# Cluster stage: where the unit vectors are turned to rows, on which engine they are copied out, and where a constant is waited for

### Which function is being tuned?

```python
def _ln_c(v, eps=1e-06):
    m = jnp.mean(v, axis=1, keepdims=True)
    s = jnp.var(v, axis=1, keepdims=True)
    return (v - m) / jnp.sqrt(s + eps)

def _L3_conv_ref(feature, ...):
    xn = l2norm(feature, axis=1)                       # unit vectors
    sa = jax.nn.softmax(conv2d(xn, conv_up_w, conv_up_b, 1), axis=1)
    sa_flat = sa.reshape(N, K, H * W)
    x_flat = xn.reshape(N, C, H * W)
    up = jnp.einsum('nkl,ncl->nkc', sa_flat, x_flat) - jnp.sum(sa_flat, axis=-1)[:, :, None] * centroids[None]
    up = l2norm(l2norm(up, axis=2).reshape(N, K * C), axis=1)
    up = up @ upfc_w.T + upfc_b
    ...
    return jax.nn.relu(conv2d(h, t2_w, t2_b, 0))

x = x + _L3_conv_ref(_ln_c(x), ...)
```

### Which lines change?

Each chunk is turned by TensorE within the norm's loop, two chunks behind the current one, into two banks (6 and 7) instead of four; the last two are turned behind the loop. VectorE instead of ScalarE copies the rows out of PSUM, three chunks behind in its own loop and the last three after it. ScalarE's wait for the constant (`c6.ones`) stands at the exponential that reads it instead of ahead of the first square.

```diff
@@ norm_pe
                 if s != 6:
                     variance_pe(pe, s, i)
+                elif i >= 2:
+                    rows6_pe(pe, i - 2)
@@ rows6_pe
             pe.wait_ge(c6.unit, i + 1)
-            if i >= 4:
-                pe.wait_ge(cv[6].rows_sb, i - 3)
+            if i >= 2:
+                pe.wait_ge(cv[6].rows_sb, i - 1)
             for t in range(TPC):
                 at = i * CH + t * TILE
-                mm = nc.tensor.transpose(ps[(2, 3, 6, 7)[i % 4]][:, t * TILE:(t + 1) * TILE], cv[6].compact[:, at:at + TILE], ident[:])
+                mm = nc.tensor.transpose(ps[6 + i % 2][:, t * TILE:(t + 1) * TILE], cv[6].compact[:, at:at + TILE], ident[:])
@@ norm6_act
             def length_exp(i):
                 nr = silu[:, i % 2]
                 act.wait_ge(c6.len_log, i + 1)
+                act.wait_ge(c6.ones, 1)
                 nc.scalar.activation(nr, nr, ACT.Exp, scale=-0.5, bias=c6.raised[:, 0:1]).then_inc(c6.len_ready, 1)
 
             nc.scalar.preload_act_table_set(LN_EXP)
-            act.wait_ge(c6.ones, 1)
             square_act(act, 6, 0)
@@ norm6_dve
+            def unit(i):
+                dve.wait_ge(c6.len_ready, i + 1)
+                nc.vector.tensor_tensor(chunk(v6.compact, i), ps[i % 4][:], silu[:, i % 2], ALU.mult).then_inc(c6.unit, 1)
+
+            def rows_out(i):
+                dve.wait_ge(v6.rows_ready, i + 1)
+                nc.vector.tensor_copy(c6.rows[i][:, :, 0:C], ps[6 + i % 2][:].rearrange("p (t c) -> p t c", t=TPC)).then_inc(v6.rows_sb, 1)
+
             for i in range(NCH):
                 if i:
                     norm_mult(dve, 6, i - 1)
                 longer(i)
                 if i:
-                    dve.wait_ge(c6.len_ready, i)
-                    nc.vector.tensor_tensor(chunk(v6.compact, i - 1), ps[(i - 1) % 4][:], silu[:, (i - 1) % 2], ALU.mult).then_inc(c6.unit, 1)
+                    unit(i - 1)
+                if i >= 3:
+                    rows_out(i - 3)
             norm_mult(dve, 6, NCH - 1)
-            dve.wait_ge(c6.len_ready, NCH)
-            nc.vector.tensor_tensor(chunk(v6.compact, NCH - 1), ps[(NCH - 1) % 4][:], silu[:, (NCH - 1) % 2], ALU.mult).then_inc(c6.unit, 1)
+            unit(NCH - 1)
+            for i in range(NCH - 3, NCH):
+                rows_out(i)
@@ vlad_pe
             norm_done(pe, 6)
-            pe.wait_ge(c6.unit, NCH)
-
-            for i in range(NCH):
-                rows6_pe(pe, i)
+            rows6_pe(pe, NCH - 2)
+            rows6_pe(pe, NCH - 1)
             pe.wait_ge(v6.filled, NCH)
@@ vlad_act
-            for i in range(NCH):
-                act.wait_ge(v6.rows_ready, i + 1)
-                nc.scalar.copy(c6.rows[i][:, :, 0:C], ps[(2, 3, 6, 7)[i % 4]][:].rearrange("p (t c) -> p t c", t=TPC)).then_inc(v6.rows_sb, 1)
```

### Where does the old version spend its time?

How to read it: one execution, slowest core, us unless ns; L and a number is a source line. 1 busy time by engine, 2 the same in 40 slices (tenths; PEclk the granted TensorE clock), 3 DMA queues, 4 the chain that set the end, 5 groups by cost and what they waited for, 6 DMA issues and landing times. The chain is left out here.

```text
span 1465.5 us, 19423 instructions
## 1 busy us (share of the span) xinstructions
PE 1136.0 (78%) x5427; PEld 742.8 (51%) x5427; DVE 823.5 (56%) x1982; ACT 725.2 (49%) x1555; POOL 595.1 (41%) x605
## 2 busy tenths in 40 slices
PE   7466667655574999977589988699996886899993
PEld 2354455444443877653345535355552445576662
DVE  2797776778757322227668845555566227443333
ACT  5454433333354444437344466666667255455453
POOL 4777777777501777761000000100001000677773
PEclk9688777866676999998789999799999897899996
DMA  7778778769602111127498600020001102111115
GB/s 212 221 231 279 233 242 277 225 208 293 188 8 61 53 49 51 50 76 210 129 170 166 128 1 0 25 92 0 1 1 72 58 1 58 44 50 51 52 49 176
DMA packets 118069, 164.61 MB, mean 112 GB/s; under 512 B 23764, under 2 KB 81256, under 8 KB 117485
## 3 DMA queue, kind: packets, MB, share of 16 engines
q0 software_dynamic: 32128, 93.24, 20.6%
q1 hardware_dynamic: 85551, 69.60, 17.9%
q10 hardware_dynamic: 288, 0.52, 0.1%
HBM read 143.68 MB, written 20.54 MB: 112 GB/s over the span
## 5 line engine op out<-in xcount | busy, mean ns | idle before, releaser
L2402 POOL DMA_INDIRECT arena<-quad_table,index x256 | 251.1, 981 | 88.1 <-issue 74.3
L2128 DVE SCALAR_TENSOR_TENSOR spare<-arena,corner,spare 128x128 f32<-128x128 f32 x768 | 225.8, 348 | 74.7 <-ACT spare L1681 67.7
L993 POOL DMA_INDIRECT arena<-x_rows,sparse_index x142 | 137.7, 969 | 228.7 <-DVE sparse_index L849 186.0
L869 PE MATMUL bank<-wbig,arena 128*128 x426 | 171.3, 512 | 0.0
L998 POOL DMA_INDIRECT y_rows<-scaled,sparse_index x142 | 143.3, 1009 | 48.8 <-issue 38.9
L1577 PE MATMUL bank<-hid,deform_w 128*128 128x128 f32 x558 | 111.5, 383 | 42.9 <-ACT hid L1691 42.9
L1681 ACT ACTIVATE spare<-arena,corner 128x128 f32<-128x128 f32 x256 | 85.2, 394 | 114.3 <-DMA arena<-quad_table,index 92.0
L886 PE MATMUL bank<-wbig,hid 128*128 (+1 forms) x994 | 134.9, 276 | 0.0
L1571 PE MATMUL bank<-ident,spare 128*128 128x128 f32 x279 | 56.2, 331 | 96.9 <-DVE spare L2128 96.5
L1577 PEld LDWEIGHTS bank<-hid,deform_w 128*128 128x128 f32 x558 | 104.0, 288 | 53.2 <-ACT hid L1691 53.2
L886 PEld LDWEIGHTS bank<-wbig,hid 128*128 128x128 f32 (+1 forms) x994 | 122.7, 192 | 0.2 <-issue 0.2
(11 more groups left out here) (337 smaller groups left out, 2237.9 us busy)
## 6 DMA issues: line engine op xcount, KB each, us to landing
arena<-gates_dram SPq DMA_DIRECT2D x5, 2048.0 KB, 14.1
arena<-gates_dram SPq DMA_DIRECT2D x5, 1280.0 KB, 13.6
wbig<-_L_conv_embedding_inputs SPq DMA_DIRECT2D x16, 392.0 KB, 6.4
quad_table<-rowmaj SPq DMA_DIRECT2D x16, 256.0 KB, 4.6
arena<-quad_table,index POOLq DMA_INDIRECT x256, 3.8
x_rows<-rowmaj SPq DMA_DIRECT2D x16, 256.0 KB, 2.4
xpad<-y_rows SPq DMA_DIRECT2D x16, 256.0 KB, 3.4
flat<-y_rows SPq DMA_DIRECT2D x16, 256.0 KB, 3.8
```

The costliest lines, as they stand in the source:

```text
L869: mm = nc.tensor.matmul(ps[1 + 2 * part + j % 2][:, 0:wide], t_.x[:, j % 2], wbig[:, at], start=True, stop=True)
L993: nc.gpsimd.indirect_dma_start(out=t_.xin[:, j % GATHER_RING], out_offset=None, in_=m.x_rows, in_offset=row).then_inc(t_.gathered[j % GATH ...
L2128: ins = nc.vector.scalar_tensor_tensor(dst, src, w, dst, ALU.mult, ALU.add)
L2402: nc.gpsimd.indirect_dma_start(out=quads(u, k), out_offset=None, in_=d.table[t // IT], in_offset=row).then_inc(d.gathered[u][k // 3], 16)
```

### How fast was the old version?

| | us |
|---|---|
| median of 3 runs | 1462.39 |
| lowest and highest run | 1461.63, 1468.63 |
| profiled execution, its own time | 1467.34 |
| span of its trace | 1465.5 |
| TensorE busy | 1136.0 (78%) |
| VectorE busy | 823.5 (56%) |
| ScalarE busy | 725.2 (49%) |
| GpSimd busy | 595.1 (41%) |

### What did the forecast say?

The stage's end was taken as set by the norm's ScalarE-VectorE loop, then TensorE's block of turnings. Savings of 5.1 + 1.7 - 0.1 = 6.7 us gave 1455.6 us, 8 times in 10 between 1452.5 and 1459.5.

### What happened to the run time?

New time over old: 0.9965, so close to no change.

| | before | after |
|---|---|---|
| median of 20 runs, us | 1465.84 | 1459.55 |
| lowest and highest, us | 1460.53, 1470.04 | 1456.48, 1465.44 |
| profiled execution, us | 1467.34 | 1458.19 |
| span of its trace, us | 1465.5 | 1456.1 |

The ratio of after to before is 0.9965, with a 95% interval of 0.9954 to 0.9977: 0.35% faster, 5.1 us of 1465.84 (3.4 to 6.7). The two medians alone lie 6.29 us apart, within that interval.

What follows compares the result with a forecast made beforehand.

Steps and rivals of the forecast that it cites:

- The convolution's start: Behind the norm's loop: convolution at about 1137.8 instead of 1142.84, with two turnings left ahead of it; about 5.1 us saved.
- copy and hand-over: Between the last unit product and the last turning: VectorE's copy of chunk 5, 0.69 us, plus 0.25 us to TensorE.
- The loop: Norm's loop: copies and turnings moved into it nearly fit the idle time of VectorE and TensorE; 0.1 us lost.
- ScalarE's wait for the constant ahead of its first squares: Start of the cluster stage: the first square follows the first centring product, without a 2.55 us wait; 1.5 to 1.8 us saved.
- The step that failed: Behind the convolution's start: the sum held no term for a change in the convolution's own time.
- The price of a turning: TensorE's transposing of one chunk: 0.83 us, from the old block's 6.61 us, used in the loop and behind it.
- a danger for the loop: TensorE at 1.2 GHz in the loop: about 5.1 us a chunk against 3.09, ending at about 1468 us; slower given 0.03.

### Why was the prediction wrong in its time, and where its sum missed?

**Main cause of the outcome.** The kernel became 0.35% faster (ratio 0.9965, 0.9954 to 0.9977; 5.1 us). Taken from the last products of the layer before to the einsum's first product, in one trace each, the stage's path shrank from 61.30 to 55.76 us: 5.03 us because six of eight chunks are turned within the loop, 1.77 us because the first squares no longer wait for the constant, less 1.27 us because the convolution now begins at TensorE's lower clock.

**The convolution's start, forecast 5.1 us sooner behind the loop: 5.03 us measured.** What stands between the last unit product and the convolution fell from 6.79 to 1.76 us. That the last turning of the changed kernel waits for the copy of chunk 5, which stands behind the last unit product on VectorE, was seen: the copy ran at 1132.98, the turning at 1133.81. That the size came out so closely is partly luck: copy and hand-over were put at 0.94 us and took 0.75, the last turning was put at 0.83 us and took 1.01 at the lower clock. The forecast's own terms give 5.0 us and not 5.1, and 1462.39 less 6.7 is 1455.7 and not 1455.6; each slip is under 0.1 us.

**The loop, forecast to lose 0.1 us: no loss measured.** From the first logarithm to the last unit product, VectorE's last write of unit vectors, it took 25.58 us before and 25.57 after, and 25.57 to 25.59 in all six traces. It is a round trip between ScalarE and VectorE of 3.09 us a chunk. The copy of 0.68 us fitted into VectorE's idle time of 1.11 us a chunk, and the turning, 0.60 us, into TensorE's 1.14 us.

**ScalarE's wait for the constant ahead of its first squares, forecast to be worth 1.7 us: 1.77 us in the stretch before the first logarithm.** With the wait put back and all else kept, the convolution started 1.79 us later; so the two parts of the change, the turnings and the wait, add up at that point.

**The step that failed: that the convolution would keep its 15.66 us.** The sum stopped at the convolution's start and so put what lies behind it at nothing, without a reason. There 1.27 us were given back, so that 5.54 of the 6.7 us arrived at the einsum: the convolution took 16.92 us, with a granted clock of 0.51 in its first 2.6 us. TensorE had been idle for 3.13 us before the last two turnings, and they ran at 0.50. The reason was visible before: 32 transposes in 6.61 us after an idle stretch of 7.71 us, at a granted clock of 0.54, and the convolution at 1.00 behind them. The block of turnings had carried the slow stretch on the convolution's behalf: the clock rose from 0.50 to 1.00 within the block's last 0.6 us. With six of eight turnings gone the convolution meets it. Two runs show it from both sides. With TensorE kept busy in the idle stretch by three products that nobody reads, the changed kernel's convolution took 15.66 us again and the einsum came 1.72 us sooner; with TensorE kept busy by eight such products in the kernel before, the block took 3.68 us instead of 6.61. With the last copies moved from VectorE to ScalarE the convolution's start was still slow (granted clock 0.56 in its first 3.4 us, 17.18 us in all), so VectorE's copies are not the cause.

The Trainium skill, in "TensorE: Matmul & The Clock Gate", section "What's actually happening", says of the gate that "the default state is throttled, and activity releases the throttle". The traces agree: the granted clock was 0.50 in the turnings after the idle time and 1.00 where the same turnings followed other products.

**The price of a turning, 0.83 us a chunk, was a price at 1.2 GHz for nearly all of the block (granted clock 0.54).** At 2.4 GHz the four transposes of one chunk take 0.60 us by themselves, and eight chunks in a row 3.68 us, 0.46 us a chunk. The prediction named 1.2 GHz as a danger for the loop, where the turnings ran at a granted clock of 1.00 (1113 to 1125 us), and not for the two turnings and the convolution behind it.

**The time itself.** 6.7 us were taken from 1462.39 us, a median of three runs, and gave 1455.6 with a range up to 1459.5; 1459.55 was measured. Over twenty runs the kernel before has a median of 1465.84, so 3.45 us of the miss of 3.95 us lies in the starting point: of all terms of the forecast time this one was off the most. The range allowed little for it, though those three runs spread from 1461.63 to 1468.63. The saving forecast, 6.7 us, lies at the upper edge of the measured 3.4 to 6.7 us.

**What stays open.** Behind the einsum's first product the trace after is another 0.96 us shorter (28.31 to 27.35 us up to the start of the layer's last sum). Of this 0.76 us lie in the einsum's own 64 matmuls (3.60 to 3.27 us up to the start of those that follow) and in the eight behind them (3.96 to 3.53 us); their granted clocks were 0.50 and 0.89 before, 0.56 and 1.00 after. In the four runs of the experiments this stretch, whose code none of them changes, took 27.50 to 27.93 us, among them 27.58 us in the kernel before with TensorE kept busy. So it is not shown that the change shortens it.

### What carries over to other kernels?

A block of TensorE work that follows an idle stretch may have been measured at the lower clock, as here the eight turnings after 7.71 us of idle time. When it is moved away, the next block can pay part of that price, here 1.27 us, so a sum has to go on until the clock is back at its upper level in both versions. Look at the granted clock in short windows around every idle stretch of TensorE, and divide a block's time by what the same instructions take elsewhere at the upper level (here 6.61 against 3.68 us). When the gain sought is half a per cent, the starting time needs a range of its own, and the stage is better measured from a mark just ahead of the change.

### What did the runs show of the hardware that was not expected?

Products that nobody reads can pay: eight of them ahead of the block of turnings, with nothing else changed, made the kernel before faster by 0.26% (ratio 0.9974, 0.9954 to 0.9995, so just clear of 1), since they filled time in which TensorE waited anyway and the 32 transposes then took 3.68 us instead of 6.61. Turnings alone brought the clock back: in the kernel before TensorE did nothing else from 1136.30 us, after 7.71 us of idle time, until the convolution at 1142.84 us, and its granted clock was 0.50 up to 1142.30 us and 1.00 from 1142.50 us. And with the last three copies moved from VectorE to ScalarE the convolution began 0.39 us sooner than in the changed kernel, but the einsum only 0.13 us, as more of the convolution then ran at the lower clock (17.18 against 16.92 us).
